# Token tile rounds of an attention layer on eight cores: gated products and remote evacuation on DVE, a new order of DVE, ACT and PE work, output bias added in the FFN

### What is the reference?

```python
def local_and_remote(x):                      # x: (4, 4096, 1024), layer-normed
    q, k, v = split(x @ qkv_w + qkv_b)        # 16 heads of 64
    local = _local_attention(q, k, v)         # window of 128 keys
    pooled = x.reshape(B, 64, 64, D).mean(axis=2)
    rq = x @ rq_w + rq_b                      # 4 latent heads of 64
    rk, rv = split(pooled @ rkv_w + rkv_b)
    lattn = softmax(rq @ rk.T / 8, where chunk is in the past)
    remote = (lattn @ rv) @ rout_w + rout_b
    gate = sigmoid(local @ gl_w + remote @ gr_w)     # one per token and head
    mixed = gate * local + (1.0 - gate) * remote
    return mixed @ out_w + out_b

def ffn(x):                                   # ternary weights, 8 bit activations
    gate = silu(bitlinear(x, w_gate))
    up = bitlinear(x, w_up)
    return bitlinear(gate * up, w_down)

xn = layernorm(x)
return x + local_and_remote(xn) + ffn(xn)
```

### What does the change do?

In the attention stage DVE now multiplies both `m1` and `m2`, one after the other, and evacuates the remote product with its bias; GpSimd only issues the output DMAs. At the head of a round DVE computes the gate's logit of tile t-1 before the first row maximum, and the gate itself between the first maximum and the latent scores; the second row maximum comes after these. On ACT the gate's exponential leads the round, and values copies and slab sums are ordered anew. On PE the first half of the remote product is multiplied before the last two steps of the tile, and the transposes of the latent probabilities go ahead of a q chunk; the transposed sum of `m1` and `m2` keeps its place in PE's program, and awaits both. The output bias isn't added to the residual any more: its row is loaded at the FFN's start and GpSimd adds it there to the attention output, before the final sum.

```diff
--- before.py
+++ after.py
...
@@ -199,6 +198,7 @@
     atl = AT("atl", [128, 2, D], F32, F0 + 172032)
     yb = AT("yb", [128, 2, D], F32, F0 + 180224)
     sg_sb = AT("sg_sb", [128, 2, 512], F32, F0 + 188416)
+    outb = AT("outb", [128, D], F32, F0 + 192512)
 
     psum = nc.alloc_psum_tensor("psum", [128, 4096], F32).ap()
     pb = [psum[:, 512 * i:512 * i + 512] for i in range(8)]
@@ -292,7 +292,6 @@
                     (bins[:, :], bins_in[:, :]), (qkb[:, :], qkb_in[:, :]),
                     (rqb[:, :], rqb_in[:, :]), (rkvb[:, :], rkvb_in[:, :]),
                     (vb[:, :], vb_in[:, :]), (routb[:, :], routb_in[:, :]),
-                    (outb[:, :], outb_in[:, :]),
                     (glgr[:, :, :], glgr_in[:, :, :]),
                 ]:
                     e.dma_start(out=dst, in_=src).then_inc(const_in, 16)
@@ -494,7 +493,7 @@
             "(c p) n -> p c n", p=128)).then_inc(wq_in, 16)
 
 
-        e.wait_ge(const_in, 16 * 10)
+        e.wait_ge(const_in, 16 * 9)
         e.wait_ge(wv_in, 16)
         n = 0
         for r in range(10):
@@ -676,6 +672,13 @@
                                     vext[:, (t + 1 - kc) % 3, h, :],
                                     start=(kc == 0), stop=(kc == 1))
             inst.then_inc(a_mm, 1)
+
+        def remote(half):
+            for pair in range(2):
+                inst = e.matmul(pb[6 + half][:, :], lpT[:, pair, :],
+                                RVO[:, pair, 512 * half:512 * half + 512],
+                                start=(pair == 0), stop=(pair == 1))
+            inst.then_inc(r_mm, 1)
 
 
         e.wait_ge(init_ready, 1)
@@ -790,12 +793,6 @@
                         inst = e.matmul(dst, m2[:, f], identb[:, :],
                                         start=False, stop=True)
                     inst.then_inc(mt_mm, 1)
-            if nxt:
-                if prev:
-                    e.wait_ge(mt_evac, 2 * t - 1)
-                else:
-                    e.wait_ge(k_evac, 2 * t + 6)
-                qk_chunk(pb[6], 0, 1, t + 2).then_inc(q_mm, 1)
             if now:
                 e.wait_ge(pt_evac, 4 * t + 2)
                 e.wait_ge(a_evac, 4 * t + 1)
@@ -805,6 +802,12 @@
                 e.transpose(bank[:, 0:128], lpb[:, 0:128], identb[:, :])
                 e.transpose(bank[:, 128:256], lpb[:, 128:256],
                             identb[:, :]).then_inc(lt_mm, 1)
+            if nxt:
+                if prev:
+                    e.wait_ge(mt_evac, 2 * t - 1)
+                else:
+                    e.wait_ge(k_evac, 2 * t + 6)
+                qk_chunk(pb[6], 0, 1, t + 2).then_inc(q_mm, 1)
             if prev:
                 e.wait_ge(mt_evac, 2 * t)
                 for half in range(2):
@@ -827,26 +830,21 @@
                     e.wait_ge(q_evac, 2 * t + 3)
                 v_chunk(pb[7], 0, t + 2).then_inc(v_mm, 1)
             if now:
+                if prev:
+                    e.wait_ge(o_evac, 2 * t)
+                else:
+                    e.wait_ge(q_evac, 2 * t + 4)
+                remote(0)
                 e.wait_ge(ex_done, 4 * t + 4)
                 e.wait_ge(pt_evac, 4 * t + 3)
                 p_turn(t, 3)
                 e.wait_ge(a_evac, 4 * t + 2)
                 values(t, 2)
-                for half in range(2):
-                    if half == 0 and prev:
-                        e.wait_ge(o_evac, 2 * t)
-                    elif half == 0:
-                        e.wait_ge(q_evac, 2 * t + 4)
-                    elif nxt:
-                        e.wait_ge(v_evac, 2 * t + 5)
-                    else:
-                        e.wait_ge(o_evac, 2 * t - 1)
-                    for pair in range(2):
-                        inst = e.matmul(pb[6 + half][:, :], lpT[:, pair, :],
-                                        RVO[:, pair,
-                                            512 * half:512 * half + 512],
-                                        start=(pair == 0), stop=(pair == 1))
-                    inst.then_inc(r_mm, 1)
+                if nxt:
+                    e.wait_ge(v_evac, 2 * t + 5)
+                else:
+                    e.wait_ge(o_evac, 2 * t - 1)
+                remote(1)
             if nxt:
                 e.wait_ge(r_evac, 2 * t + 1)
                 v_chunk(pb[6], 1, t + 2).then_inc(v_mm, 1)
@@ -991,25 +989,24 @@
             e.wait_ge(rvo_step, 3 * pair + 2)
             e.tensor_copy(RVOg[:, pair, :], zt[:, :]).then_inc(rvo_step, 1)
 
+        def o_copy(half, k):
+            e.wait_ge(o_mm, 2 * k + half + 1)
+            sl = slice(512 * half, 512 * half + 512)
+            e.tensor_tensor(out=obuf[:, k % 2, sl], in0=pb[7 - half][:, :],
+                            in1=xres[:, k % 2, sl],
+                            op=Alu.add).then_inc(o_evac, 1)
+
+        def r_copy(half, t):
+            e.wait_ge(r_mm, 2 * t + half + 1)
+            sl = slice(512 * half, 512 * half + 512)
+            e.tensor_tensor(out=rem[:, sl], in0=pb[6 + half][:, :],
+                            in1=routb[:, sl], op=Alu.add).then_inc(r_evac, 1)
+
         gs = 0
         for t in range(NT + 1):
             now = t < NT
             nxt = t + 1 < NT
             prev = t >= 1
-            if now:
-                row_max(t, 0)
-                row_max(t, 1)
-                e.wait_ge(ls_mm, t + 1)
-                lsc = pb[6][:, 0:256].rearrange("p (h l) -> p h l", h=4)
-                e.tensor_reduce(out=lm[:, :], in_=lsc, axis=AX.X,
-                                op=Alu.max).then_inc(lmx_done, 1)
-                e.wait_ge(lmx_done, t + 1)
-                e.tensor_tensor(out=lsf[:, :, :], in0=lsc,
-                                in1=lm[:, :].unsqueeze(2).broadcast_to(
-                                    [128, 4, 64]),
-                                op=Alu.subtract).then_inc(lsub, 1)
-            if nxt:
-                k_copy(pb[7], 0, t + 2)
             if prev:
 
                 e.wait_ge(a_evac, 4 * t)
@@ -1029,10 +1026,8 @@
                 e.wait_ge(gstep, gs)
                 e.tensor_tensor(out=zt[:, :], in0=zt[:, :], in1=rgl[:, :],
                                 op=Alu.add).then_inc(z_gate, 1)
-            if nxt:
-                k_copy(pb[6], 1, t + 2)
             if now:
-                pt_copy(t, 0)
+                row_max(t, 0)
             if prev:
                 e.wait_ge(e_gate, t)
                 e.tensor_scalar(out=et[:, :], in0=et[:, :], scalar1=1.0,
@@ -1042,14 +1037,25 @@
                 e.reciprocal(out=zt[:, :], in_=et[:, :]).then_inc(gstep, 1)
                 gs += 1
                 e.wait_ge(gstep, gs)
-                if t >= 2:
-                    e.wait_ge(m2_done, t - 1)
                 e.tensor_scalar(out=gb[:, :], in0=zt[:, :], scalar1=-1.0,
-                                scalar2=1.0, op0=Alu.mult,
-                                op1=Alu.add).then_inc(b_gate, 1)
+                                scalar2=1.0, op0=Alu.mult, op1=Alu.add)
                 e.tensor_tensor(out=ga[:, :], in0=zt[:, :], in1=rs[:, :],
                                 op=Alu.mult).then_inc(gstep, 1)
                 gs += 1
+            if now:
+                e.wait_ge(ls_mm, t + 1)
+                lsc = pb[6][:, 0:256].rearrange("p (h l) -> p h l", h=4)
+                e.tensor_reduce(out=lm[:, :], in_=lsc, axis=AX.X,
+                                op=Alu.max).then_inc(lmx_done, 1)
+                e.wait_ge(lmx_done, t + 1)
+                e.tensor_tensor(out=lsf[:, :, :], in0=lsc,
+                                in1=lm[:, :].unsqueeze(2).broadcast_to(
+                                    [128, 4, 64]),
+                                op=Alu.subtract).then_inc(lsub, 1)
+                row_max(t, 1)
+            if nxt:
+                k_copy(pb[7], 0, t + 2)
+            if prev:
                 e.wait_ge(gstep, gs)
                 if t >= 2:
                     e.wait_ge(mt_mm, 2 * (t - 1))
@@ -1058,7 +1064,16 @@
                     in0=AVs[:, :, 0:64], in1=ga[:, :].unsqueeze(
                         2).broadcast_to([128, NH, HD]),
                     op=Alu.mult).then_inc(m1_done, 1)
+            if now:
+                pt_copy(t, 0)
+            if prev:
+                e.tensor_tensor(
+                    out=m2[:, :].rearrange("p (h d) -> p h d", h=NH),
+                    in0=rem[:, :].rearrange("p (h d) -> p h d", h=NH),
+                    in1=gb[:, :].unsqueeze(2).broadcast_to([128, NH, HD]),
+                    op=Alu.mult).then_inc(m2_done, 1)
             if nxt:
+                k_copy(pb[6], 1, t + 2)
                 q_copy(pb[7], 0, t + 1)
             if now:
                 pt_copy(t, 1)
@@ -1083,33 +1098,29 @@
                         [128, 4, 64]), op=Alu.mult).then_inc(lnorm, 1)
                 row_max(t, 2)
                 row_max(t, 3)
-            if nxt:
-                q_copy(pb[6], 1, t + 1)
-            if now:
                 e.wait_ge(lt_mm, t + 1)
                 if prev:
```

(78 more changed lines are left out.)

### What does the profiler show before the change?

One profiled execution on the slowest core, in us unless ns is written; L12 is line 12 of the kernel. 1 busy time (PEld: TensorE's weight loads), 2 busy tenths in 40 slices (PEclk: granted clock), 3 DMA queues, 4 the chain that ended last, 5 costly groups with the idle time before them and its releaser, 6 DMA issues.

```text
span 1499.2 us, 24651 instructions; the slowest of 8 cores (1491.0 to 1499.2 us)
## 1 busy us (share of the span) xinstructions
PE 1174.8 (78%) x9088; PEld 654.2 (44%) x9088; DVE 723.1 (48%) x1236; ACT 622.4 (42%) x945; POOL 187.2 (12%) x166
## 2 busy tenths in 40 slices
PE   0424778888888888725677089999999999999987
PEld 0212456666666666412222044444444444444443
DVE  4466456767666667624554343333344333333421
ACT  1557345555655655627666832211222222122300
POOL 1284002232232232200000000000000000000000
PEclk9755799999999999957888589999999999999999
DMA  9997434465464464457777811100111111010010
GB/s 210 218 220 216 120 84 129 142 167 158 128 181 144 129 187 137 142 160 263 237 237 228 263 44 36 36 11 26 36 36 36 36 36 34 3 36 29 29 56 28
DMA packets 47813, 174.11 MB, mean 116 GB/s; under 512 B 5584, under 2 KB 7888, under 8 KB 41552
## 3 DMA queue, kind: packets, MB, share of 16 engines
q1 hardware_dynamic: 36576, 145.27, 32.3%
q0 software_dynamic: 11120, 27.27, 7.5%
HBM read 162.03 MB, written 20.97 MB: 122 GB/s over the span
## 4 chain that ended last, share of the span: by engine, by line
PE 63%; DVE 11%; DMA 8%; ACT 8%; issue 7%; SPq 1%; DVEq 0%; ACTq 0%; POOLq 0%; POOL 0%; PEldq 0%; PEld 0%
PE psum L1470 14%; PE psum L1472 13%; PE psum L1483 8%; PE psum L1485 7%; PE psum L609 5%; DMA xb<-x_own 4%; PE psum L617 4%; ACT slab L1314 4%; PE psum L814 4%; DVE m L1056 3%; DMA slab<-wu_l 2%; PE psum L1457 2%; DVE smax L925 1%; PE psum L664 1%; PE psum L632 1%
## 5 line engine op out<-in xcount | busy, mean ns | idle before, releaser
L1470 PE MATMUL psum<-WG,XQ 128*128 128x512 fp8e4 x1024 | 400.4, 391 | 72.7 <-DVE H L1386 44.0
L1472 PE MATMUL psum<-WU,XQ 128*128 128x512 fp8e4 x1024 | 399.7, 390 | 0.0
L1323 ACT ACTIVATE sg_sb<-psum,gsc 128x512 f32<-128x512 f32 x128 | 87.0, 686 | 480.7 <-PE psum L1470 480.6
L1483 PE MATMUL psum<-WD,xh 128*128 128x512 fp8e4 x512 | 196.1, 383 | 6.4 <-DVE yb L1416 6.4
L1485 PE MATMUL psum<-WD,xh 128*128 128x512 fp8e4 x512 | 196.1, 383 | 0.0
L1470 PEld LDWEIGHTS psum<-WG,XQ 128*128 128x128 bf16 x1024 | 102.8, 100 | 201.2 <-issue 90.3
L1386 DVE SCALAR_TENSOR_TENSOR H<-psum,usc,sg_sb 128x512 f32<-128x512 f32 x128 | 95.9, 749 | 194.3 <-ACT sg_sb L1323 194.3
L609 PE MATMUL psum<-XN,Wqkv 128*128 128x128 bf16 x2112 | 135.2, 225 | 36.8 <-DVE lsf L1007 23.6
L1472 PEld LDWEIGHTS psum<-WU,XQ 128*128 128x128 bf16 x1024 | 102.4, 100 | 124.0 <-issue 12.8
L1375 DVE TENSOR_SCALAR xh<-psum 128x1024 bf16<-128x1024 f16 x64 | 41.3, 687 | 217.5 <-PE psum L1457 217.5
L609 PEld LDWEIGHTS psum<-XN,Wqkv 128*128 128x128 bf16 x2112 | 126.3, 101 | 42.4 <-issue 42.1
(11 more groups left out here) (161 smaller groups left out, 1441.1 us busy)
## 6 DMA issues: line engine op xcount, KB each, us to landing
slabA<-wg_l SPq DMA_DIRECT2D x32, 512.0 KB, 7.0
slabA<-wu_l SPq DMA_DIRECT2D x32, 512.0 KB, 7.3
slabA<-wd_l SPq DMA_DIRECT2D x32, 512.0 KB, 7.3
slab<-wg_l SPq DMA_DIRECT2D x16, 1024.0 KB, 7.4
slab<-wu_l SPq DMA_DIRECT2D x16, 1024.0 KB, 8.8
slab<-wd_l SPq DMA_DIRECT2D x16, 1024.0 KB, 8.4
xb<-x_own SPq DMA_DIRECT2D x16, 512.0 KB, 25.8
xb<-x_other SPq DMA_DIRECT2D x16, 512.0 KB, 7.4
```

Source lines behind the costliest of these rows:

```text
L1470: gi = e.matmul(bg[:, :], XQ[:, t % 4, kk, :], WG[:, kk, sl], start=(kk == 0), stop=(kk == 7))
L1472: ui = e.matmul(bu[:, :], XQ[:, t % 4, kk, :], WU[:, kk, sl], start=(kk == 0), stop=(kk == 7))
L1483: e.matmul(pd[:, 0:512], xh[:, k % 2, kc, :], WD[:, kc, 0:512], start=(kc == 0), stop=(kc == 31))
```

### How fast was the old version?

| | |
|---|---|
| time, 3 runs | 1501.53 us median (1500.33 to 1501.53) |
| the profiled execution | 1500.73 us, span 1499.2 us on the slowest core (1491.0 to 1499.2) |
| PE busy | 1174.8 us (78%) |
| DVE busy | 723.1 us (48%) |
| ACT busy | 622.4 us (42%) |
| GpSimd (POOL) busy | 187.2 us (12%) |
| 284 to 640 us, in the attention rounds | PE 296.46, DVE 243.14, ACT 211.33, POOL 93.04 us busy of 356.00; granted clock 0.98; DMA share 0.50 |
| 640 to 700 us, the FFN begins | PE 22.71 us busy of 60.00; DMA share 0.73, 236 GB/s |
| 900 to 1499 us, FFN | PE 584.41, DVE 205.72, ACT 119.68, POOL 8.52 us busy of 599.00 |

### What was predicted before the run?

No engine was full in the 27.54 us attention rounds; PE's operand waits counted. Terms 1.4 + 0.7 - 0.5 - 0.2 + 0.3 = 1.7 us, discounted to 1.45, over 15 rounds about 22 us: 1479 us, range 1468 to 1493.

### Did it help?

Faster: a run takes 3.2% less time than it did.

The changed kernel takes 1453.45 us (median of 3 runs, lowest 1452.93; 1453.74 with a fourth of 1480.82), the kernel before 1500.93 us (median of 4). The ratio is 0.9681, with a 95% interval of 0.9668 to 0.9695: faster by 3.2%, about 47 us. Now and then, whatever the kernel, the cores of one die show a lower granted clock and take longer; times and ratios here leave such executions out (1480.82 us of the changed kernel, 1529.14 us with `m2` alone moved to DVE, 1562.5 and 1549.15 us with the new head order alone, 1486.53 and 1494.45 us with the head order and the output bias). The forecast was 1479 us with a range that went down to 1468, so the direction was right and the size was half of what came.

A forecast was written before the change was run, and what follows sets the result against it.

The forecast's parts named there:

- the 1.4 us wait ahead of the transposed sum: Attention round, PE: both products ready before PE finishes the scores, so this wait goes; 1.4 us a round gained.
- the one held product: DVE's product, held by GpSimd's to 2.94 us; two in a row on DVE were to take 2.1 us.
- the second v chunk: Attention round: first remote half multiplied earlier, so 0.3 us back of about 1.0 us lost there.
- The step with the wrong sign: lsf: Head of the round on DVE: six small gate steps and the row maximum push lsf back, 0.2 us more.
- The step that was too dear: lpb: PE's lpb transposes before the q chunk: hides the 0.7 us mixT wait, adds some 0.5 us waiting for lpb.
- The discount: On the attention round's sum: 1.7 us cut to 1.45, since freed waits partly reappear.
- the two terms that were right but small: Attention round: 1.4 us from PE's wait ahead of the transposed sum, 0.3 us at the second v chunk.
- 2 us off and 2 us on for the DMA: Bias load of 0.5 MB leaves one DMA-heavy stage and enters another: some 2 us off, 2 us on.
- The rival that was named: ACT: gate's exponential behind a slab sum awaiting DMA; lsf slips 2.5 us, net +0.8 a round, 1514 us; slower: 0.07.

### Why was the prediction right in its direction and only half in its size?

**Main cause.** The kernel got 47 us faster because a round of the attention stage went from 27.49 to 24.67 us, and it did so because PE's waits for DVE and ACT shrank while PE's own work stayed at about 23.6 us a round. Fifteen rounds take 43.9 us less: 15 times 2.82 us make 42.3, and the rest lies in single longer rounds, as one or two of 29.1 us on most cores of the kernel before. By the runs that undo or do one part: the new order on DVE at the head of a round together with the output bias moved off GpSimd's share of that stage gives 2.00 us a round (kernel before with only these two parts: rounds of 25.49 us, 1469.95 us in all); PE's transposes of the latent probabilities (lpb) ahead of the q chunk 0.35 us (without it the changed kernel takes 1461.25 us); the remote evacuation on DVE with its first half multiplied earlier 0.41 us (without it 1467.08 us, of which 4 us in the first round). They add up to 2.76 of 2.82 us. With the first two parts alone PE's wait for the products is already gone, and from the k chunk behind lsf (the latent scores less their row maximum) to the transposed sum it takes 6.22 us as in the changed kernel. Moving the second product from GpSimd to DVE, which the change is named for, adds 0.06 us: with it back on GpSimd the changed kernel takes 1457.1 us, and the intervals of the two ratios overlap (0.9674 to 0.9723, 0.9668 to 0.9695).

**What held.** The forecast said that PE has short waits for DVE and ACT, and that early products would take away the 1.4 us wait ahead of the transposed sum: from the start of the k chunk behind lsf to the transposed sum a round went from 7.68 to 6.22 us, 1.46 us. It said that the two products would take less than the one held product: they take 1.22 us each against 2.94 (the forecast had 1.05 each, 0.17 too few, which changed nothing, as 1.8 us were to spare). It gave 0.3 us for the second v chunk, and that stretch went from 3.84 to 3.43 us, 0.41.

**The step with the wrong sign: lsf.** The forecast charged 0.2 us a round, because six gate steps and a row maximum would push lsf back. It forgot that a row maximum also left: before, both stood ahead of lsf, and after, only one. The second one costs 1.13 us behind the first, the small gate steps only 0.8 us. From the first mask matmul to the k chunk behind lsf the round went from 5.05 to 4.72 us: a gain of 0.33, so an error of 0.53 us.

**The step that was too dear: lpb.** The forecast set 0.7 us, PE's wait for mixT (ACT's copies of the transposed sum), against a new wait of 0.5 us for the normalized lpb, 0.2 us in all. The wait for lpb is 0.2 us. And it counted only PE's order against the wait for mixT, while ACT also reaches the mixT copies earlier: with PE's order put back alone the wait is 0.43 us, not 0.72. From the transposed sum to the output projection the round went from 3.92 to 3.28 us: 0.64 us, an error of 0.44.

**The discount.** Another 0.25 us a round was taken off because freed waits partly come back elsewhere. None did: the four stretches lost 1.46 + 0.33 + 0.64 + 0.41 = 2.84 us, the round got 2.82 us shorter, and what lies between them kept its length, as the 3.90 us from the output projection to the first v chunk in both kernels. PE, at 23.57 of 24.67 us, still had idle time to give. So of the 1.37 us between the 1.45 forecast and the 2.82 measured, but for rounding, 0.53 are lsf, 0.44 lpb and mixT, 0.25 the discount, and 0.17 the two terms that were right but small.

**The collision that was missed.** The forecast knew that DVE's product was held by GpSimd's, but not that the gate's logit, moved to the head of the round, would fall into GpSimd's 2.35 us sum of x and output bias. In the change this can't be seen, since that sum is gone from the stage; the forecast gave its move nothing, 2 us off and 2 us on for the DMA. That its sum had no collision to pay for was luck. With the order changed and the sum left where it was, the 0.18 us logit product took a median of 1.22 us, and the kernel took 1496.39 us, a gain of 5 us. With the sum moved away too it took 1469.95 us. So moving a sum for which PE doesn't wait in the kernel before is worth 26 us in the company of the new order (23.5 us by the rounds alone, 411.0 against 387.5). About 13 us of that are 8 rounds that were 1.6 us longer, with matmuls at a lower granted clock behind a wait of 1.94 us or more for lsf. Its worth in the old order wasn't measured. The Trainium skill ("SBUF — State Buffer", SBUF: two separate sides) states the rule: a DVE operation with two SBUF inputs and a GpSimd operation that reads SBUF share a port pair, and the one that comes second waits until the first has ended. The trace agrees: in the round looked at, the logit product started 1.15 us into the 2.35 us sum and ended as it ended.

**The rival that was named.** A slab sum on ACT ahead of the gate's exponential was to cost 2.5 us a round. It didn't: the exponential starts 0.1 us after the logit is there, in a gap of ACT of 1.1 us.

**Left open.** About 3.5 us of the 47 lie outside the rounds. The kernels that load the bias row late tend to reach the first latent scores sooner (median of the cores 188.6 us in the changed kernel, 193.6 before), but the kernel with the new head order and the bias move reached them at 191.9, and the cores of one run differ by 5 us and more, so it isn't settled. It isn't known either how the 0.41 us of the remote part split between DVE's evacuation, PE's earlier first half and ACT's order.

### What carries over to other kernels?

Where one engine computes most of the time and stops for short waits, take its stream apart between fixed instructions and count for each stretch what stands ahead of the operand that comes last, what leaves that queue as well as what joins it; the stretches add up to the round, and here no discount was due. Before an operation with two SBUF inputs is moved on DVE, look at what GpSimd does at the new time, even if nobody waits for it: an addition that cost nothing where it was held a 0.18 us product for a full microsecond once the two met. And when the same part is worth about 17 us on the old kernel and at most 4, within the spread, on the new one, as the product on DVE was here, it is not the part that matters but the overlap that it takes away.

### What did the runs show of the hardware?

In the kernel before with only the new order at the head of a round, waits of 1.94 to 2.3 us on PE, in rounds that otherwise ran at a granted clock of 1.00, were followed in 8 of 15 rounds by slow matmuls, in the one looked at by matmuls at a mean clock of 0.56, and such a round is 1.6 us longer; other rounds with the same wait of 1.94 us stayed at 1.00; waits of 1.36 us in the kernel before and of 1.0 us in the changed kernel left the clock at 1.00 in nearly all rounds. Why the same wait was followed by the lower level in one round and not in the next stays open. So with the new order on the kernel before and nothing else a hold of about 1 us on DVE cost up to 2.5 us of the round (27.95 against 25.49 us). The hold itself depends on operands. In the attention rounds DVE copies and sums that read PSUM kept their 0.69 us while GpSimd's sums ran, and products of two SBUF operands were stretched, from 0.18 to 1.22 us and from 1.22 to 2.94 us. They are not the only kind: in the layer norm stage of the kernel with the new head order and the bias move, DVE's 128x1024 f32 subtraction of the mean from SBUF to SBUF, with one value per partition as its other operand, took 0.75 us on its own and up to 2.65 us where it ran beside GpSimd's work.
